# One-head cross-attention of a four-layer decoder: two sequences per step, in two column groups, with the weight products done for all sequences together

## The chip, the core and the metric

The program runs on one core of a Trainium2 chip. It is one launch that computes a whole decoder of four layers. The metric is the device time of one execution, in microseconds (us), lower is better; a run gives one time, and the median of several is quoted. The profile is of one execution.

Engines are named as in the profile: PE is TensorE (PEld its weight loads), DVE is VectorE, ACT is ScalarE, POOL is GpSimd, SP is the engine that issues the DMAs. PSUM is the matmul output memory, eight banks of 512 float32 per partition.

## What is computed around the change

The last cross-attention of the decoder has one head. `x` is 32 sequences of 56 tokens, 128 wide; the context is 32 sequences of 1500 rows, 96 wide, all float32.

```python
def _L3_xattn_ref(query, key, value, Wq, bq, Wk, bk, Wv, bv):
    q = jnp.einsum('bqd,dh->bqh', query, Wq) + bq
    k = jnp.einsum('bkd,dh->bkh', key, Wk) + bk
    v = jnp.einsum('bkd,dh->bkh', value, Wv) + bv
    scores = jnp.einsum('bqh,bkh->bqk', q, k)
    weights = jax.nn.softmax(scores, axis=-1)
    return jnp.einsum('bqk,bkh->bqh', weights, v)
...
x = x + _L3_xattn_ref(_layernorm(x, axis=-1), ctx_768, ctx_768, L3_xattn_Wq, L3_xattn_bq, ...)
```

Both kernels use that the key weight can be applied to the queries and the value weight to the averages, so that no key or value is ever built: with a column of ones added to the context (DA = 97 columns, the bias being one more row of the weights), scores = (q Wk) ctx, the softmax numerators average the context rows, the column of ones gives their sum, and the 97-wide average goes through Wv at the end.

## The kernel before

The decoder runs its twelve steps one after the other; between steps every engine passes a barrier. Activations are held in SBUF with the 128 features on the partitions and all 32 x 56 = 1792 tokens along the free axis; `ch(c)` is one of four chunks of 448 tokens.

`split_cross` (L1303) is a cross-attention step. It normalizes `x` while it loads its weights, forms all queries (`project_q`), and calls the attention for its number of heads: `cross_attention16` for 16, `cross_attention` (L647) for 4 and for 1. With one head it then adds the result `o` to `x` with one DVE instruction over all 1792 tokens (L1329).

`cross_attention` with nheads = 1 works on one sequence at a time, 32 times. Everything is written out by engine; an engine runs its own list in order and waits on semaphores. For sequence b:

- SP loads the context twice: as columns (`ctx_t`, 96 x 1500, L750) and as rows (`ctx_r`, 125 x 12 x 97, in two DMAs of 112 and 13 partitions, L755). Two buffers of each: the columns of b wait until the scores of b - 2 are done, the rows of b until the sums of b - 2 are.
- PE passes the 56 queries through Wk (L795), and ACT moves them out of PSUM (L889, `q_ctx`).
- PE forms the scores in three chunks of 500 context rows (L806), into PSUM banks 0 to 2, on 56 of 128 partitions.
- DVE takes the maximum of each chunk (L959) and of the three (L962); ACT writes exp(score - max) for 1500 columns (L909, `probs`).
- PE turns the probabilities, 12 blocks of 125 context rows (L819, with a 72 x 72 identity since the block is padded to 72 partitions); ACT moves two thirds (L902) and DVE one third (L969) into `probs_t`.
- PE sums the context rows with them, 12 accumulated products with 56-column weights (L838); DVE divides (L949, L952, `averages`).
- PE turns the averages (L845), ACT moves them (L917), PE passes them through Wv (L849), DVE copies the output (L932).

The step is software-pipelined. On PE one step is: Wv of b - 3, Wk of b + 1, scores of b, turn of b - 1, turn of the averages of b - 2, sums of b - 1. The scores of b wait for the exp of b - 1, since there is one set of score banks:

```python
                    if since(b, 1) or t >= 1:
                        pe.wait_ge(exp_done, b * NT + t)
                    for c in range(3):
                        pe.matmul(k.bank(c, 0, K3, p1=RT), qp[:, par, t * RT:(t + 1) * RT],
                                  cx.t[:, par, c * K3:(c + 1) * K3], start=True, stop=True).then_inc(score_ready, 1)
```

Before the first step POOL fills the row of ones, `probs` and `averages` (L762 to L767), and PE waits for all three.

A float32 matmul of the source is two MATMUL records in the trace (with two weight loads); a transpose is one.

Two other places of the program are used for comparison: the four-head step, which runs the same `cross_attention` code with 112 score rows, and `cross_attention16` and `self_attention`, some of whose products write to separate groups of 32 or 64 output partitions (L1146: four groups of 32, `self_attention` L448: two groups of 56 that start at partitions 0 and 64).

Of the kernel before, what the change touches and what calls it, by code (L numbers as in the profile page):

```python
# [13 lines left out]
ALU = mybir.AluOpType  # L14
ACT = mybir.ActivationFunctionType
AX = mybir.AxisListType
# [5 lines left out]
NB = 32  # L22
S = 56
T = NB * S
NCH = 4
CH = T // NCH
# [6 lines left out]
NK = 1500  # L33
DC = 96
KT = 12
KW = NK // KT
DA = DC + 1
# [7 lines left out]
def ch(c):  # L45
    return slice(c * CH, (c + 1) * CH)
# [40 lines left out]
@contextmanager  # L87
def signals(nc, *names, settle=False):

    st = ExitStack()  # L90
    turn = "_b" if WAITING and WAITING[-1][1] == "" else ""
    sems = [st.enter_context(nc.semaphore(n + turn)) for n in names]
    yield sems
    if settle:
        with nc.Block() as block:
            @block.gpsimd
            def _(pool):
                for s in sems:
                    pool.sem_clear(s)
    else:  # L100
        for s in sems:
            nc.gpsimd.sem_clear(s)
    while WAITING:
        WAITING.pop()[0].close()
    if settle:
        st.close()
    else:
        WAITING.append((st, turn))
# [105 lines left out]
def norm_and_load(k, loads):  # L214

    layer_norm(k, k.x, k.xn, loads=loads)
# [10 lines left out]
def add_projection(k, weight, src, bias=None):  # L227

    nc = k.nc
    with signals(nc, "out_ready", "summed") as (out_ready, summed), nc.Block() as block:  # L230
        @block.tensor
        def _(pe):
            project(pe, k, 0, weight, src, out_ready)

        @block.vector
        def _(dve):
            own = Chain(dve, summed)
            for c in range(NCH):
                dve.wait_ge(out_ready, c + 1)
                if bias is None:  # L240
                    own(dve.tensor_tensor(k.x[:, ch(c)], k.x[:, ch(c)], k.bank(c), ALU.add))
                else:
                    own(dve.scalar_tensor_tensor(out=k.x[:, ch(c)], in0=k.bank(c), scalar=bias, in1=k.x[:, ch(c)],
                                                 op0=ALU.add, op1=ALU.add))
# [69 lines left out]
def since(b, back):  # L314

    return not isinstance(b, int) or b >= back
# [18 lines left out]
def before(b, ahead):  # L335

    return not isinstance(b, int) or b + ahead < NB
# [282 lines left out]
def project_q(k, wq, q, scale, bias=None):  # L620

    nc = k.nc
    with signals(nc, "q_ready", "moved") as (q_ready, moved), nc.Block() as block:
        @block.tensor
        def _(pe):
            project(pe, k, 0, wq, k.xn, q_ready)

        @block.vector
        def _(dve):
            own = Chain(dve, moved)  # L630
            for c in range(NCH):
                dve.wait_ge(q_ready, c + 1)
                if bias is None:
                    own(dve.tensor_scalar(q[:, ch(c)], k.bank(c), scale, None, ALU.mult))
                else:
                    own(dve.tensor_scalar(q[:, ch(c)], k.bank(c), bias, scale, ALU.add, ALU.mult))
# [663 lines left out]
                finish(NB - 1)  # L1300


def split_cross(k, name, nheads, bias):  # L1303

    nc = k.nc
    q, o = k.w[0], k.w[1]
    with ExitStack() as st:
        wt = k.sb(st, "xa_w", [D, 2, D])
        wka = k.sb(st, "xa_wk", [D, DA])
        wva = k.sb(st, "xa_wv", [DA, D])  # L1310
        vec = k.sb(st, "xa_b", [D, 2])
        norm_and_load(k, [
            (wt[:, :, :], k.dram[name + "_w"]),
            (wka[:, :], k.dram[name + "_wk"]),
            (wva[:, :], k.dram[name + "_wv"]),
            (vec[:, :], k.dram[name + "_b"])])
        scale = (D // nheads) ** -0.5 if nheads > 1 else 1.0
        project_q(k, wt[:, 0, :], q, scale, vec[:, 0:1] if bias else None)
        if nheads == HEADS:
            cross_attention16(k, q, wka[:, :], wva[:, :], o)  # L1320
        else:
            cross_attention(k, nheads, q, wka[:, :], wva[:, :], o)
        if nheads > 1:
            add_projection(k, wt[:, 1, :], o, vec[:, 1:2])
        else:
            with signals(nc, "summed") as (summed,), nc.Block() as block:
                @block.vector
                def _(dve):
                    dve.tensor_tensor(k.x[:, :], k.x[:, :], o[:, :], ALU.add).then_inc(summed, 1)  # L1329
                    dve.wait_ge(summed, 1)  # L1330


def top2_mask(own, dve, l, lower, greater, equal, rank, mask):
# [1308 lines left out]
def decoder(nc, dram, out):  # L2642
    with ExitStack() as st:
        k = Core(nc, st, dram)
        load_constants(k)
        steps = {0: retention, 1: film_conv_layer, 3: causal_attention, 4: lambda k: split_cross(k, "L1x", 4, False),
                 7: lambda k: split_cross(k, "L2x", 16, True), 10: lambda k: split_cross(k, "L3x", 1, True),
                 2: lambda k: mixture(k, "L0f", 9, ACT.Gelu_apprx_tanh, "gates_l0"),
                 5: lambda k: mixture(k, "L1f", 8, ACT.Relu, "gates_l1"),
                 6: delta_rnn, 8: encoder_mixture, 9: rope_attention, 11: scaled_linear}  # L2650
        for n in STAGES:
            steps[n](k)
        store_result(k, out)
# [130 lines left out]
```

## Time and profile before

| | |
|---|---|
| median of 3 runs | 4521.15 us (4514.38 to 4531.15) |
| the profiled execution's own time | 4518.71 us |
| its span | 4516.9 us |
| mean granted clock of TensorE | 0.914 |
| busy share over the span | PE 84%, PEld 53%, DVE 53%, ACT 41%, POOL 30% |
| DMA | 165.23 MB, mean 37 GB/s |

How to read it: the time is the median of whole executions; the span is that of the one execution that was profiled, from its first to its last instruction, and 1.8 us shorter than that execution's own time. Positions such as 4231.89 are us from the start of the span. The one-head step is only a part of it, near the end. A clock of 1.00 is 2.4 GHz, 0.50 is 1.2 GHz. Busy time of overlapping matmuls of one group is counted once.

### The profile page before, as it was taken

The numbers are of one execution on the slowest core, as the hardware profiler recorded it, in microseconds if no ns is written. First come the engines' busy times: TensorE is split into PE (matmuls) and PEld (weight loads), VectorE is DVE, ScalarE is ACT, GpSimd is POOL, SyncE is SP. The second block draws the span as 40 slices with busy tenths as digits, with TensorE's granted clock in tenths as the row PEclk, the third lists the DMA queues.
The fourth block names the chain that finished last, engine by engine and source line by source line (L and its number), as shares of the span: only waits on it lengthen the run. The fifth ranks groups of instructions, "written<-read, shape, count | busy, mean of one in ns | idle before, by whom it ended". The sixth has DMA issues, their size and how long they took to land. (4 is left out here: it accounts for less than half of the span.)

```text
span 4516.9 us, 80079 instructions
## 1 busy us (share of the span) xinstructions
PE 3809.9 (84%) x29403; PEld 2392.3 (53%) x29403; DVE 2384.6 (53%) x5038; ACT 1859.9 (41%) x2848; POOL 1362.4 (30%) x860
## 2 busy tenths in 40 slices
PE   6998982379879997996996999999999777786898
PEld 2676761135457775443553565555555444453565
DVE  3778766622455554127992555555553554455443
ACT  4665640134443443444312344444343444554333
POOL 0554540000110000004660767666676211121100
PEclk7999985689989999998996999999998888997999
DMA  1222210001012331110000000000000000000354
GB/s 52 67 68 58 70 42 0 0 31 64 16 39 83 86 89 41 74 39 0 1 1 23 17 20 15 20 15 20 15 20 1 8 7 7 7 0 5 80 150 110
DMA packets 51589, 165.23 MB, mean 37 GB/s; under 512 B 18842, under 2 KB 20701, under 8 KB 51341
## 3 DMA queue, kind: packets, MB, share of 16 engines
q1 hardware_dynamic: 51469, 163.69, 12.6%
q8 instruction: 68, 1.11, 0.1%
q14 instruction: 52, 0.43, 0.0%
HBM read 162.41 MB, written 1.22 MB: 36 GB/s over the span
## 5 line engine op out<-in xcount | busy, mean ns | idle before, releaser
L1257 DVE TENSOR_REDUCE max_parts<-ps 112x3 f32<-112x1500 f32 x256 | 440.6, 1721 | 516.3 <-PE ps L1107 516.3
L1051 POOL TENSOR_TENSOR added_probs<-added_probs,probs_t 125x1792 f32<-125x1792 f32 x128 | 509.7, 3982 | 56.7 <-ACT probs_t L1234 47.2
L1234 ACT ACTIVATE probs_t<-ps 125x1792 f32<-125x1792 f32 x192 | 319.7, 1665 | 475.9 <-PE ps L1133 475.9
L1107 PE MATMUL ps<-keys_t,q_masked 32*112 32x500 f32 x1536 | 286.4, 632 | 54.3 <-DVE max_parts L1257 41.5
L1130 PE MATMUL ps<-q_masked,keys_t 32*125 32x224 f32 x3072 | 302.0, 375 | 3.0 <-ACT neg_max_rows L1227 0.5
L397 POOL MEMSET vin<- 128x64 f32 x6 | 0.9, 153 | 972.3 <-SPq L365 972.3
L2174 POOL TENSOR_SCALAR scores<-scores,top 112x1500 f32<-112x1500 f32 x32 | 178.1, 5566 | 308.3 <-DVEq L2399 308.3
L1507 ACT ACTIVATE hidden<-ps,expert_w 128x448 f32<-128x448 f32 x272 | 172.4, 635 | 239.5 <-PE ps L1478 216.8
L806 PE MATMUL ps<-ctx_t,q_ctx 97*112 97x500 f32 (+1 forms) x576 | 266.5, 600 | 4.7 <-ACT q_ctx L889 2.8
L1133 PE MATMUL ps<-neg_max_rows,ones 1*125 1x224 f32 x3072 | 265.4, 356 | 0.0
L1914 POOL TENSOR_TENSOR faded<-state,work 128x256 f32<-128x256 f32 x112 | 125.5, 1121 | 446.6 <-issue 353.1
L959 DVE TENSOR_REDUCE max_parts<-ps 112x1 f32<-112x500 f32 (+1 forms) x288 | 194.4, 675 | 118.9 <-PE ps L806 112.7
L1478 PE MATMUL ps<-x_norm,expert_w 128*128 128x448 f32 x544 | 220.3, 549 | 15.6 <-DMA expert_w<-in_L0f_e 8.0
L838 PE MATMUL ps<-ctx_r,probs_t 125*112 125x97 f32 (+1 forms) x2304 | 232.7, 257 | 0.1
L1130 PEld LDWEIGHTS ps<-q_masked,keys_t 32*125 32x125 f32 x3072 | 174.3, 185 | 97.3 <-issue 49.6
L838 PEld LDWEIGHTS ps<-ctx_r,probs_t 125*112 125x112 f32 (+1 forms) x2304 | 221.3, 162 | 2.6 <-DVE probs_t L969 0.2
L1051 POOL TENSOR_TENSOR added_probs<-probs_t 125x1792 f32<-125x1792 f32 x32 | 127.5, 3985 | 292.8 <-ACT probs_t L1234 292.8
L902 ACT COPY probs_t<-ps 125x448 f32<-125x448 f32 (+1 forms) x192 | 84.3, 471 | 318.2 <-PE ps L819 315.6
L1493 PE MATMUL ps<-hidden,expert_w 128*128 128x448 f32 x544 | 215.2, 539 | 0.0
L2212 PEld LDWEIGHTS ps<-join_norm,exps 112*125 112x125 f32 x1536 | 188.2, 200 | 41.7 <-issue 40.9
L1524 DVE SCALAR_TENSOR_TENSOR gated<-ps,expert_w,gate_rows 128x448 f32<-128x448 f32 x64 | 43.8, 684 | 311.8 <-PE ps L1493 311.8
L2375 DVE MAX8 candidates<-scores 112x8 f32<-112x75 f32 x1280 | 182.7, 223 | 26.7 <-issue 17.1
(420 smaller groups left out, 7774.3 us busy)
## 6 DMA issues: line engine op xcount, KB each, us to landing
ctx_t<-in_ctx_t SPq DMA_DIRECT2D x96, 562.5 KB, 4.7
ctx_r<-in_ctx_r SPq DMA_DIRECT2D x96, 509.2 KB
ctx_cols<-in_ctx_t SPq DMA_DIRECT2D x32, 562.5 KB, 4.2
gate_rows<-gates_l SPq DMA_DIRECT2D x16, 896.0 KB, 5.3
ctx_r<-in_ctx_r SPq DMA_DIRECT2D x96, 59.1 KB
expert_w<-in_L0f_e SPq DMA_DIRECT2D x9, 514.5 KB, 3.4
expert_w<-in_L1f_e SPq DMA_DIRECT2D x8, 514.5 KB, 3.6
enc_ff<-in_L2f_ff SPq DMA_DIRECT2D x4, 514.5 KB, 3.3
```

What stands on the lines that cost most here:

```text
L806: pe.matmul(k.bank(c, 0, K3, p1=RT), qp[:, par, t * RT:(t + 1) * RT], cx.t[:, par, c * K3:(c + 1) * K3], start=True, stop=True).then_inc(s ...
L838: mm = pe.matmul(k.bank(SUM_BANK, 0, DA, p1=RT), pt[:, pb, kt, :], cx.r[:, cpar, kt, :], start=(kt == 0), stop=(kt == KT - 1))
L959: own(dve.tensor_reduce(mxp[:, pb, c:c + 1], k.bank(c, 0, K3, p1=RT), AX.X, ALU.max))
L1051: pool.tensor_tensor(added[:, :, :, :], before, pt[:, u % 3], ALU.add).then_inc(units_added, 1)
L1107: mm = pe.matmul(k.bank(MAX_BANK + i % 3, 0, K3, p1=R), qm[group(g), par, at:at + R], kt[group(g), par, c * K3:(c + 1) * K3], start=True, ...
L1130: pe.matmul(k.bank(S_BANK + g, 256 * j, 256 * j + GS, p1=KW), kt[group(g), par, n * KW:(n + 1) * KW], qm[group(g), par, g * GS:(g + 1) * G ...
L1133: mm = pe.matmul(k.bank(S_BANK + g, 256 * j, 256 * j + GS, p1=KW), ones[32 * g:32 * g + 1, :], nrow[32 * g:32 * g + 1, par, :], start=Fals ...
L1234: act.activation(pt[:, u % 3], score_banks(), ACT.Exp).then_inc(exp_done, 1)
L1257: dve.tensor_reduce(parts[:, par, 3 * w:3 * w + 3], k.ps[0:R, MAX_BANK:MAX_BANK + 3, 0:K3], AX.X, ALU.max).then_inc(tops_read, 1)
L1478: pe.matmul(k.bank(f), w1(par, f), k.xn[:, ch(c)], start=True, stop=True).then_inc(up_ready, 1)
L1493: mm = pe.matmul(k.bank(4 + c % 2), w2(par, f), hid[:, c % 2, f, :], start=(f == 0), stop=(f == FC - 1))
L2212: mm = pe.matmul(k.bank(6 + n // KB, (n % KB) * S, (n % KB + 1) * S, p1=KW), ex[:, par, t, n * KW:(n + 1) * KW], joinn[:, par, t, :], star ...
```

## The change

With one head, `split_cross` now calls a new function, `cross_attention1`, which handles a pair of sequences n = 0 to 15 per step.

- The two sequences of a pair stand in partitions 0 to 55 and 64 to 119 (`SP` = 64, `RG` = 120). Scores (L1396) and sums (L1426) are issued for one sequence and the other in turn, into the same banks at output partitions 0 and 64. The turn of the probabilities (L1410), of the averages (L1434), the maximum, the exp and all moves handle both sequences in one instruction.
- The maximum over all three banks is one DVE instruction (`maximum`), which waits for the last of the six score products.
- All queries pass Wk ahead of the loop, in four products of 448 tokens, moved by one ACT copy into `work2`; POOL stages two sequences of it per step (`qst`). The averages of all sequences are kept in `work3` and pass Wv behind the loop, in four products of 448 tokens (L1456), each of which DVE adds to `x`. The add over all tokens in `split_cross` is gone.
- SP loads two sequences at a time, into two buffers of two sequences each; the loads of the first two pairs are issued at once.

```diff
+def cross_attention1(k, qf, wka, wva):
...
+    TURN_BANK, SUM_BANK, AVG_BANK = 3, 6, 7
+    qp, pv = k.w[2], k.w[3]
...
+                def body(i, par, n):
+                    if before(n, 2 + NB - NP):
+                        sp.wait_ge(scores_ready, n + 1)
+                        sp.sem_inc(sp_turns, 1)
+                        load_columns(n + 2, par)
+                        sp.wait_ge(sum_ready, n + 1)
+                        sp.sem_inc(sp_turns, 1)
+                        load_rows(n + 2, par)
+                for n in range(2):
+                    load_columns(n, n)
+                    load_rows(n, n)
+                over_later_pairs(sp, body, NP)
...
+                pool.memset(cxt[DC:DA, :, :, :], 1.0).then_inc(ones_set, 1)
+                pool.wait_ge(ones_set, 1)
+                pool.wait_ge(qp_moved, 1)
+                over_later_pairs(pool, body, NP)
...
+                def scores(i, n, par):
+                    pe.wait_ge(ctx_t_in[par], i * 32 + 32)
+                    pe.wait_ge(qp_staged, n + 1)
+                    if since(n, 1):
+                        pe.wait_ge(exp_done, n)
+                    for c in range(3):
+                        for a in range(2):
+                            mm = pe.matmul(k.bank(c, 0, K3, p0=SP * a, p1=SP * a + S), qst[:, par, a, :],
+                                           cxt[:, par, a, c * K3:(c + 1) * K3], start=True, stop=True)
+                    mm.then_inc(scores_ready, 1)
...
+                        for j in range(TB):
+                            kt = c * TB + j
+                            mm = pe.transpose(k.bank(TURN_BANK + c, j * RG, (j + 1) * RG, p1=KW),
+                                              p[:, par, kt * KW:(kt + 1) * KW], k.ident[0:RG, 0:RG])
...
+                            for a in range(2):
+                                mm = pe.matmul(k.bank(SUM_BANK, 0, DA, p0=SP * a, p1=SP * a + S), pt[:, par, kt, lanes(a)],
+                                               cxr[:, par, a, kt, :], start=(kt == 0), stop=(kt == KT - 1))
...
+                def body(i, par, n):
+                    scores(i, n, par)
+                    if since(n, 1):
+                        turn(n - 1, 1 - par)
+                    if since(n, 2):
+                        turn_averages(n - 2, par)
+                    if since(n, 1):
+                        total(i * 64 if par == 0 else i * 64 + 64, n - 1, 1 - par)
+                for c in range(NCH):
+                    mm = pe.matmul(k.bank(TURN_BANK + c, p1=DA), wka, qf[:, ch(c)], start=True, stop=True)
+                mm.then_inc(qp_ready, 1)
...
+                pe.wait_ge(at_moved, NP)
+                for c in range(NCH):
+                    pe.matmul(k.bank(c), wva, pv[0:DA, ch(c)], start=True, stop=True).then_inc(out_ready, 1)
...
+                act.copy(qp[0:DA, :].rearrange("p (c n) -> p c n", c=NCH),
+                         k.ps[0:DA, TURN_BANK:TURN_BANK + NCH, 0:CH]).then_inc(qp_moved, 1)
...
+                    own(dve.tensor_reduce(mxp[:, :], k.ps[0:RG, 0:3, 0:K3], AX.X, ALU.max))
...
+                for c in range(NCH):
+                    dve.wait_ge(out_ready, c + 1)
+                    own(dve.tensor_tensor(k.x[:, ch(c)], k.x[:, ch(c)], k.bank(c), ALU.add))
...
-        else:
-            with signals(nc, "summed") as (summed,), nc.Block() as block:
-                @block.vector
-                def _(dve):
-                    dve.tensor_tensor(k.x[:, :], k.x[:, :], o[:, :], ALU.add).then_inc(summed, 1)
-                    dve.wait_ge(summed, 1)
```

How the order on PE changes, first one sequence of the one-head step before, late in the step (a transpose is printed as MATMUL with `ident`; xN is N of the source's products):

```order
L795 MATMUL ps<-work,xa_wk 97x56
L806 MATMUL ps<-ctx_t,q_ctx 56x500 x3
L819 MATMUL ps<-ident,probs 125x72 x12
L845 MATMUL ps<-ident,averages 97x72
L838 MATMUL ps<-ctx_r,probs_t 56x97 x12
L849 MATMUL ps<-averages_t,xa_wv 128x56
```

and then the last pair of the changed kernel up to the end of its step:

```order
L1396 MATMUL ps<-ctx_cols,q_staged 56x500 x6
L1410 MATMUL ps<-ident,probs 125x120 x12
L1434 MATMUL ps<-ident,averages 97x120
L1426 MATMUL ps<-ctx_rows,probs_t 56x97 x24
L1410 MATMUL ps<-ident,probs 125x120 x12
L1434 MATMUL ps<-ident,averages 97x120
L1426 MATMUL ps<-ctx_rows,probs_t 56x97 x24
L1434 MATMUL ps<-ident,averages 97x120
L1456 MATMUL ps<-work,xa_wv 128x448 x4
```

Per pair there are as many score and sum products as before for two sequences, half as many transposes, and no product with a weight; those come once, four at a time.

On SP, one sequence in the loop before (ISA and REGISTER_ALU are address and wait work):

```order
L749 REGISTER_ALU
L750 ISA
L750 DMA ctx_t<-in_ctx_t 96x1500
L755 ISA
L755 DMA ctx_r<-in_ctx_r 112x1164
L755 ISA
L755 DMA ctx_r<-in_ctx_r 13x1164
```

and one pair in the loop of the changed kernel:

```order
L1349 ISA
L1349 DMA ctx_cols<-in_ctx_t 96x1500
L1349 ISA
L1349 DMA ctx_cols<-in_ctx_t 96x1500
L1355 ISA
L1355 DMA ctx_rows<-in_ctx_r 112x1164
L1355 ISA
L1355 DMA ctx_rows<-in_ctx_r 13x1164
L1355 ISA
L1355 DMA ctx_rows<-in_ctx_r 112x1164
L1355 ISA
L1355 DMA ctx_rows<-in_ctx_r 13x1164
```

The same DMAs of the same shapes are issued, two sequences together; none is saved.

## Rows read from the trace of the kernel before

**Rows 1.** Windows: the middle of the one-head step (busy us of each engine, clock, DMA share, GB/s)

```profile
4300.00:4400.00 100.00, 91.86 (x612) 61.40 (x611) 40.90 (x104) 31.08 (x65) 0.00 (x0) 1.00 0.57 151
```

**Rows 2.** Timeline of PE, one sequence of that step (start us, us, what)

```profile
4347.05 0.37 PE L795 MATMUL ps<-work,xa_wk 128*97 x2 [0.62 <-DVE work L932]
4347.35 2.72 PE L806 MATMUL ps<-ctx_t,q_ctx 97*56 97x500 f32 x6
4350.00 1.53 PE L819 MATMUL ps<-ident,probs 72*125 72x72 f32 x12
4351.37 0.25 PE L845 MATMUL ps<-ident,averages 72*97 72x72 f32 x1
4351.55 2.23 PE L838 MATMUL ps<-ctx_r,probs_t 125*56 125x97 f32 x24
4353.70 0.43 PE L849 MATMUL ps<-averages_t,xa_wv 97*128 97x56 f32 x2
4354.75 0.37 PE L795 MATMUL ps<-work,xa_wk 128*97 x2 [0.62 <-DVE work L932]
```

**Rows 3.** Timeline: the step's first load and first scores, its last add

```profile
4231.89 0.33 SPq L750 DMA_DIRECT2D ctx_t<-in_ctx_t  x1
4239.02 5.14 PE L806 MATMUL ps<-ctx_t,q_ctx 97*56 97x500 f32 x6
...
4489.63 2.02 DVE L1329 TENSOR_TENSOR x_res<-x_res,work 128x1792 f32<-128x1792 f32 x1 [0.32 <-PEq L696]
```

**Rows 4.** Timeline of PE: products in four and in two column groups

```profile
2906.72 0.96 PE L1146 MATMUL ps<-probs_t,values 125*32 125x224 f32 x16
...
4206.47 1.01 PE L448 MATMUL ps<-v_rows,probs_t 128*56 128x18 f32 x32 [0.43 <-ACT work L559]
```

**Rows 5.** Timeline: the four-head step, same code with 112 rows

```profile
1500.13 1.46 PE L819 MATMUL ps<-ident,probs 112*125 112x112 f32 x12
1500.76 0.97 ACT L902 COPY probs_t<-ps 125x448 f32<-125x448 f32 x2 [2.60 <-PE ps L819]
1501.62 1.52 ACT L909 ACTIVATE probs<-ps,neg_max 112x1500 f32<-112x1500 f32 x1
1501.63 0.62 DVE L969 COPY probs_t<-ps 125x448 f32<-125x448 f32 x1 [0.43 <-PE ps L819]
```

**Rows 6.** Costliest groups of the page: the maximum over three banks

```profile
L1257 DVE TENSOR_REDUCE max_parts<-ps 112x3 f32<-112x1500 f32 x256 | 440.6, 1721 | 516.3 <-PE ps L1107 516.3
```

**Rows 7.** DMA issues of the one-head step: xcount, KB each, us to landing

```profile
ctx_t<-in_ctx_t SPq DMA_DIRECT2D x32, 562.5 KB, 5.5
ctx_r<-in_ctx_r SPq DMA_DIRECT2D x32, 509.2 KB
ctx_r<-in_ctx_r SPq DMA_DIRECT2D x32, 59.1 KB
```

**Rows 8.** Windows: two sequences' loads at once, and 128-partition weight loads (columns: Rows 1)

```profile
4233.00:4241.00 8.00, 3.05 (x7) 1.50 (x8) 0.02 (x1) 0.41 (x2) 4.48 (x3) 0.54 0.99 255
...
1000.00:1050.00 50.00, 50.00 (x134) 25.27 (x133) 10.47 (x16) 21.97 (x35) 0.00 (x0) 1.00 0.16 58
```

**Rows 9.** Timeline: 448-token products at full and at half clock, POOL's fill

```profile
4220.23 1.88 PE L171 MATMUL ps<-work,avg 128*128 128x448 f32 x4
4225.69 4.94 PE L222 MATMUL ps<-x_norm,xa_w 128*128 128x448 f32 x8 [3.57 <-PEq L159]
...
4232.04 2.59 POOL L762 MEMSET ctx_t<- 1x3000 f32 x1 [34.20 <-POOLq L623]
```

**Rows 10.** Costliest groups of the page: an ACT pass over 1792 columns

```profile
L1234 ACT ACTIVATE probs_t<-ps 125x1792 f32<-125x1792 f32 x192 | 319.7, 1665 | 475.9 <-PE ps L1133 475.9
```

**Rows 11.** Second sequence's scores, and the clock of a window in them (columns: Rows 1)

```profile
4246.81 4.39 PE L806 MATMUL ps<-ctx_t,q_ctx 97*56 97x500 f32 x6 [2.34 <-ACT q_ctx L889]
...
4248.00:4250.00 2.00, 2.00 (x4) 0.62 (x3) 0.72 (x2) 0.00 (x0) 0.00 (x0) 0.50 0.00 0
```

**Rows 12.** Groups by form: weight loads of the sums in the one-head step

```profile
L838 PEld LDWEIGHTS ps<-ctx_r,probs_t 125*56 125x56 f32 x768 | 64.9, 129 | 2.4
```

More of the change, by code:

```diff
@@ L1320, in split_cross @@
             cross_attention16(k, q, wka[:, :], wva[:, :], o)
+        elif nheads > 1:
+            cross_attention(k, nheads, q, wka[:, :], wva[:, :], o)
         else:
-            cross_attention(k, nheads, q, wka[:, :], wva[:, :], o)
+            cross_attention1(k, q, wka[:, :], wva[:, :])
         if nheads > 1:
             add_projection(k, wt[:, 1, :], o, vec[:, 1:2])
-        else:
-            with signals(nc, "summed") as (summed,), nc.Block() as block:
-                @block.vector
-                def _(dve):
-                    dve.tensor_tensor(k.x[:, :], k.x[:, :], o[:, :], ALU.add).then_inc(summed, 1)
-                    dve.wait_ge(summed, 1)
 def top2_mask(own, dve, l, lower, greater, equal, rank, mask):
```

156 lines of the change are left out of this document (added).

## The prediction

> **What bounds the step now.** I read the page for the whole program, then the windows over the end of the span, then PE's timeline there, then the DMA issues. Only the one-head step is touched; in the profile it runs from its first load at 4231.89 to the end of the add over all tokens, 4489.63 + 2.02 = 4491.65 [rows 3]. That is 259.8 us of the 4516.9. In its middle PE is busy 92% at full clock, DMA engines 57% at 151 GB/s, DVE 41%, ACT 31% [rows 1]: PE sets the pace. The timeline shows one sequence from 4347.05 to 4354.75, 7.70 us [rows 2]: scores 2.7, turn 1.4, turn of averages 0.2, sums 2.2, Wv 0.4, Wk 0.3, and one wait of 0.62 for DVE's copy of the last output. The reader should see that nothing else of note is idle time: 7.1 of 7.7 us is PE work. Two sequences cost 15.4 us.
>
> **PE work of a pair after the change.** Scores: a product of 500 columns is two records. Before, three products took 2.7 us. Now there are six, alternating between output partitions 0 and 64. The question is whether two column groups run side by side. No row shows it for this shape, so I bound it. Fully serial: twice 2.65, 5.3 us. Fully side by side: 2.7 us. Nearest rows: 16 records in four groups of 32 columns, 224 columns each, took 0.96 us [rows 4]; one after the other, at the rate of the scores (2.72 us for six records of 500 columns, so 0.45 us each, 0.20 us for 224 columns), they would take 3.2 us. So column groups do overlap, with 125 rows in use, more than threefold. I take 2.7. Sums: 48 records of 97 columns instead of 24. Serial: 2 x 2.15 = 4.3 us; side by side: 2.2 us, if the weight loads keep up. 32 records with the same 56-column weights in the same two groups took 1.01 us, 0.03 us each [rows 4], so 48 loads fit into 1.5 us, less than 2.2. I take 2.2. Turn: 12 transposes of 120 instead of 72 rows; with 112 rows the same twelve took 1.46 us [rows 5], against 1.53 with 72. I take 1.5, for two sequences instead of one. Turn of averages 0.3. Wk and Wv are gone from the loop. Sum: 2.7 + 1.5 + 0.3 + 2.2 = 6.7 us per pair, against 15.4.
>
> Do the others let PE do it? ACT: two copies of 480 columns (448 took 0.49 each), one exp of 1.52 (it doesn't depend on the rows: 112 rows here) [rows 5] and a small copy, 2.8 us. DVE: the maximum over three banks is one instruction of 1.72 [rows 6], then the short one over its three parts, some 0.2, a copy of 0.62 [rows 5], and the division, 0.5, together 3.0 us. The tightest loop is scores, maximum, exp, next scores: 2.7 + 0.1 + 1.72 + 0.2 + 1.52 + 0.2 = 6.4 us, because the single maximum now waits for the last chunk instead of following each. It is just under PE's 6.7, so it costs nothing as long as scores stay at 2.7. DVE's copy of the last third of `probs_t` queues behind the maximum, and is done about 2.8 us after the scores; PE wants it 3.2 us after them. Covered too.
>
> **The load becomes the bound.** One sequence is 562.5 + 509.2 + 59.1 = 1130.8 KB [rows 7], 1.158 MB; a pair is 2.316 MB, all 32 are 37.05 MB. At 6.7 us per pair this would be 346 GB/s. The step's own start shows what these very transfers reach when two sequences are queued at once: 255 GB/s over 8 us with the DMA engines busy 99% [rows 8]. The loop's middle agrees: 151 at a share of 0.57 scales to 265. So a pair takes 2.316 / 0.255 = 9.1 us of DMA, above PE's 6.7, and PE will wait some 2.4 us for columns in each pair. Is the queue kept full? The first two pairs are issued at once. The columns of n + 2 are issued when the scores of n are done, the rows of n + 2 when the sums of n are; those come at scores 2.7 + turn 1.5 + averages 0.3 + sums 2.2 = 6.7 us after the start of the scores of n + 1, so with issue and first byte (0.8 us, from the 5.5 us to landing of a 0.576 MB load [rows 7] less its share of the bandwidth, at most) at 7.5 us, and the queue would run dry at 9.1 less a landing delay of some 0.5. It stays fed, with 1 us to spare.
> The Trainium skill, "DMA: Bandwidth & Descriptors", section Specifications, gives about 358 GB/s as the limit of HBM per core. By that the whole load would take 37.05 / 0.358 = 103 us, an estimate, and PE would stay the bound. The trace disagrees, with 255 GB/s at a share of 0.99; I go by the trace.
>
> **The sum.** Time from the first load issue:
> - first bytes at 0.5, then 37.05 MB at 255 GB/s, 145.3: last rows at 145.8. The last columns are half a pair (4.5) earlier, 141.3, seen at 141.6.
> - from there PE: scores of pair 15 2.7, turn and averages 1.8, sums of pair 14 2.2, turn and averages 1.8, sums of pair 15 2.2 (its rows are in by then): 152.3. Division 0.6, turn 0.4, copy 0.3: 153.6.
> - four Wv products over 448 tokens. Four records took 1.88 us at full clock, eight 4.94 mostly at half clock [rows 9]: eight take 3.2, plus the last add, a quarter of the 2.02 [rows 3] and its wait, 0.7: 157.5. This replaces the add of 2.02 and its barrier.
> - the start is hidden. Four Wk products (3.2 to 4.9 us), an ACT pass of 1792 columns (1.67 [rows 10]) and POOL's staging (0.3) end about 6 us after the first load; POOL fills 6000 elements where 3000 took 2.59 [rows 9], 5.2 us, beside it. The first columns take 0.5 + 4.5. First scores at about 6 instead of 7.1 [rows 3], and nothing later hangs on them but the third load, queued behind 18 us of data. If this cover were gone, it would cost about 1 us.
> - clock: a wait of 2.34 us ahead of the second sequence's scores was followed by half clock, and those scores took 4.39 instead of 2.7 us [rows 11]. PE's new waits are of this length. When the clock halves the waits vanish and the work gets denser, so it can't pile up, but it uses the 1 us of slack that keeps the queue fed. Bounds: nothing, and 1.7 us (what it cost there) in each of 16 pairs, 27 us. I take 0.15 us per pair, nearer to nothing since most of it falls into the wait for data: 2.5.
>
> 160 us instead of 259.8: 99.8 saved. The profiled execution took 4518.7, so 4418.9; the median shown is 2.4 us above it, so **4421 us**.
>
> **Rivals.**
> *The load is faster (chance 0.17).* For it: 128-partition loads move 58 GB/s at a share of 0.16, which scales to 362 [rows 8], so the engines can do more; with a deep queue these may too. Against: 255 was measured with several queued. At 337 GB/s or more PE is the bound: first scores at 6, 15 x 6.7 = 100.5, then 15.9 to the end as above, 122 us, 4384. At 290 GB/s: 127.8 + 0.5 + 11.7 = 140, 4401. The 358 GB/s of the page named above would give the 4384.
> *Column groups don't overlap (0.07).* Then a pair is 5.3 + 1.5 + 0.3 + 4.3 = 11.4 us: 6 + 15 x 11.4 + 22.7 = 200, 4461. Against it is the L1146 row.
> *PE's waits halve the clock and starve the queue (0.12).* Period about 10.5 instead of 9.1: 22 us more, 4443. For it [rows 11]; against, a denser PE gets the clock back.
> *Slower (0.03).* Place: sums and scores. If the weights of one column group can't load while the other's product runs, each of the 60 records of a pair takes its load (0.13 us [rows 12]) and its full length (0.25 for a lone short one [rows 2], 0.6 for 500 columns): 48 x 0.38 + 12 x 0.73 + 1.8 = 28.8 us per pair, and 54 instead of 15.9 at the end: 6 + 15 x 28.8 + 54 = 492, 232 more than before, 4753. It decides from a period of about 15 us on, where 15 periods and the longer end fill the 259.8. Against: 0.03 us per record with just such weights [rows 4].
> The Trainium skill, "TensorEngine Tiling (Array Packing)", section Tiling Modes, says that changing the tiling mode drains the engine. Here the mode changes four times per pair. If a drain costs one short product's length, 0.25 us [rows 2], that is 1 us per pair: inside PE's wait for data in my sum, 16 us more in the first rival.
>
> **Numbers.** My forecast (4405 to 4435: 240 to 265 GB/s moves it by -5 to +9) has 0.60, the rivals 0.17, 0.07, 0.12 and 0.03, the rest 0.01 no change. Range 4390 to 4443: it leaves out the PE-bound end of the first rival, the serial case and the slower one. A measurement of this kernel tells about 0.5%, 23 us, from no change. Faster by more than that 0.96, within it 0.01, slower 0.03.
>
> **What would show it.** Right: DMA share near 1 and about 255 GB/s through the step, a period of 9.1 us, PE busy about three quarters, waiting for `ctx_cols`; score groups of 2.7 us, sums of 2.2, turn 1.5; the step 155 to 165 us long. Wrong: PE busy over 90% (faster load or serial groups, told apart by scores of 2.7 or 5.3), or clock 0.5 in long stretches.

## The result, and the profile after

| | before | after |
|---|---|---|
| median, same chip and same set | 4526.15 us (4514.38 to 4545.03, 4 runs) | 4455.21 us (4451.72 to 4462.1, 4 runs) |
| profiled execution's time, span | 4518.71, 4516.9 us | 4451.72, 4449.9 us |
| mean granted clock | 0.914 | 0.905 |
| busy: PE, PEld, DVE, ACT, POOL | 84, 53, 53, 41, 30% | 83, 52, 52, 41, 31% |
| the one-head step, first load to end of last add | 259.8 us | 193.3 us |

The ratio is 0.9844, 95% interval 0.9825 to 0.9863: faster by 71 us, where 100 were forecast, and 12 us above the range of 4390 to 4443. The step itself became 66 us shorter. It starts at different places in different executions (4226 to 4258 in the runs below) because of the stages before it, and the traced execution isn't always near the median (e2's took 4431.23, e5's 4447.89 us), so below I compare the lengths of the step beside the medians.

SP, PE and DVE at the step's two ends in the changed kernel (start us, us, what), against [rows 3]:

```profile
4233.20 1.01 SPq L1349 DMA_DIRECT2D ctx_cols<-in_ctx_t  x2
4233.24 3.22 PE L1445 MATMUL ps<-work,xa_wk 128*97 128x448 f32 x8 [1.31 <-PEq L623]
4240.95 4.96 PE L1396 MATMUL ps<-ctx_cols,q_staged 97*56 97x500 f32 x12 [4.49 <-DMA ctx_cols<-in_ctx_t]
...
4422.49 3.27 PE L1456 MATMUL ps<-work,xa_wv 97*128 97x448 f32 x8 [0.34 <-ACT work L1477]
4424.36 2.12 DVE L1537 TENSOR_TENSOR x_res<-x_res,ps 128x448 f32<-128x448 f32 x3 [0.20 <-PE ps L1456]
```

The first load is issued at 4233.20, and the last add ends at 4426.48. The Wk products run beside the load, as forecast, at their 3.2 us; the first scores come at 7.75 us, not 6, and wait for their columns. The Wv products take 3.3 us, where the sum had 3.2.

The loop, PE's timeline over one cycle of two pairs, against [rows 2]:

```profile
4297.34 5.26 PE L1396 MATMUL ps<-ctx_cols,q_staged 97*56 97x500 f32 x12 [6.16 <-DMA ctx_cols<-in_ctx_t]
4302.52 2.87 PE L1410 MATMUL ps<-ident,probs 120*125 120x120 f32 x12
4305.19 0.40 PE L1434 MATMUL ps<-ident,averages 120*97 120x120 f32 x1
4305.53 2.88 PE L1426 MATMUL ps<-ctx_rows,probs_t 125*56 125x97 f32 x48
4308.24 2.68 PE L1396 MATMUL ps<-ctx_cols,q_staged 97*56 97x500 f32 x12
4310.85 1.57 PE L1410 MATMUL ps<-ident,probs 120*125 120x120 f32 x12
4312.26 0.27 PE L1434 MATMUL ps<-ident,averages 120*97 120x120 f32 x1
4312.45 2.23 PE L1426 MATMUL ps<-ctx_rows,probs_t 125*56 125x97 f32 x48
4320.90 5.26 PE L1396 MATMUL ps<-ctx_cols,q_staged 97*56 97x500 f32 x12 [6.21 <-DMA ctx_cols<-in_ctx_t]
```

The second pair of the cycle is within 0.1 us of the forecast's terms: 2.68, 1.57, 0.27, 2.23. The first follows a wait of 6.16 us and takes about twice as long. Two pairs take 4320.90 - 4297.34 = 23.56 us, where 2 x 9.1 = 18.2 were forecast; the last three cycles take 20.0 to 21.5. What the DMAs do meanwhile, first SP's issues, then windows (PE busy, PEld, DVE, ACT, POOL, granted clock, DMA share, GB/s):

```profile
4308.66 1.86 SPq L1355 DMA_DIRECT2D ctx_rows<-in_ctx_r  x4
4310.81 0.85 SPq L1349 DMA_DIRECT2D ctx_cols<-in_ctx_t  x2
4314.94 1.86 SPq L1355 DMA_DIRECT2D ctx_rows<-in_ctx_r  x4
4317.44 0.86 SPq L1349 DMA_DIRECT2D ctx_cols<-in_ctx_t  x2
```

```profile
4233.70:4408.30 174.60, 123.57 (x1047) 73.19 (x1047) 45.75 (x74) 40.43 (x57) 9.14 (x17) 0.76 0.85 213
4286.00:4304.00 18.00, 11.84 (x88) 6.55 (x85) 4.39 (x6) 2.92 (x5) 0.55 (x2) 0.70 1.01 247
4297.00:4304.00 7.00, 6.66 (x19) 2.79 (x20) 1.37 (x1) 0.25 (x1) 0.28 (x1) 0.50 1.03 241
4305.00:4309.00 4.00, 4.00 (x55) 3.26 (x56) 1.08 (x3) 1.71 (x3) 0.00 (x0) 0.76 0.02 9
```

How to read this. Call the pair whose scores start at 4297.34 A. After the wait the clock is 0.50, and A's scores, the turn and the sums of A - 1 last until 4308.4. The rows of A + 1 wait for those sums and are issued at 4308.66, 11.3 us after A's scores began. The columns of A + 2 wait only for A's scores, which ended at 4302.6, but they are written behind the rows in SP's list, and go out at 4310.81, 8 us after they could have. In between the queue runs empty: a share of 0.02 over 4305 to 4309, beside 1.01 to 1.03 while there is something queued. The refill takes until 4320.90, PE waits 6.2 us for it, its clock falls, and the cycle starts again. PE waited 11 times for `ctx_cols`, 51.0 us together; the scores behind each of the nine waits of 4.5 us or more took 4.6 to 5.3 us, at or near half clock, those behind the other two, of 0.3 and 0.4 us, 2.73.

Where the miss of 193.3 - 160 = 33.3 us lies: from first to last bytes the load took 174.6 us at a mean share of 0.85, so, counted by the share, 25.8 us were without transfers, and the 148.8 us with them (37.05 MB at 249 GB/s) are 3.5 more than 145.3. The scores of pair 15 ran at half clock (5.26 us), so the step ended 18.2 us after the last bytes instead of 11.7, 6.5 more. Less the 2.5 that were set aside for the clock: 25.8 + 3.5 + 6.5 - 2.5 = 33.3.

### The profile page after: what moved, and what is told of

It reads as the page before. It is cut to its first block and busy times, and to the rows that moved or that the text cites. A ratio compares the mean times of both kernels' runs of the same rounds, so it can differ in the third digit from the quotient of the medians.

```text
span 4449.9 us, 78711 instructions
## 1 busy us (share of the span) xinstructions
PE 3714.4 (83%) x29083; PEld 2317.9 (52%) x29083; DVE 2334.1 (52%) x4867; ACT 1825.2 (41%) x2753; POOL 1365.1 (31%) x874
## 5 line engine op out<-in xcount | busy, mean ns | idle before, releaser
L2429 PE MATMUL ps<-ctx_t,q_ctx 97*112 97x500 f32 x384 | 186.3, 612 | 10.9 <-DMA ctx_t<-mask_bias 10.9
L1146 PE MATMUL ps<-probs_t,values 125*32 125x224 f32 x3072 | 189.6, 366 | 0.1
L2445 PE MATMUL ps<-join_norm,exps 112*125 112x56 f32 x1536 | 180.8, 276 | 7.0 <-POOL exps L2408 5.9
L1133 PEld LDWEIGHTS ps<-neg_max_rows,ones 1*125 1x125 f32 x3072 | 182.9, 187 | 1.0
L806 PE MATMUL ps<-ctx_t,q_ctx 97*112 97x500 f32 x384 | 175.3, 593 | 2.3 <-ACT probs L909 1.9
```

The costliest lines, as they stand in the source:

```text
L1133: mm = pe.matmul(k.bank(S_BANK + g, 256 * j, 256 * j + GS, p1=KW), ones[32 * g:32 * g + 1, :], nrow[32 * g:32 * g + 1, par, :], start=Fals ...
L1146: mm = pe.matmul(k.bank(P_BANK, 0, GS, p0=32 * g, p1=32 * g + 32), v[:, par, n, group(g)], pt[:, u % 3, g, j, :], start=(n == 0), stop=(n ...
L2429: mm = pe.matmul(k.bank(3 * t + c, 0, K3, p1=R), qp[:, par, t * R:(t + 1) * R], cx.t[:, par, c * K3:(c + 1) * K3], start=True, stop=True)
L2445: mm = pe.matmul(k.bank(6 + n // KB, (n % KB) * S, (n % KB + 1) * S, p1=KW), ex[:, par, t, n * KW:(n + 1) * KW], joinn[:, par, t, :], star ...
```

## The experiments

All edits are to the changed kernel, but those of e9 to e11, which put bare loads in the place of the one-head attention in the kernel before. The ratio is to the kernel before in the same set, with its 95% interval where several runs were made. "Step" is the length by the trace, as above; "loads" runs from the first load's issue to the first instruction of the next step.

| run | median us (n) | ratio | step us | share, GB/s of a long window |
|---|---|---|---|---|
| after | 4455.21 (4) | 0.9844 (0.9825 to 0.9863) | 193.3 | 0.85, 213 |
| e1_order | 4426.56 (4) | 0.9797 (0.9765 to 0.9829) | 168.5 | 1.01, 235 |
| e2_fill | 4442.74 (4) | 0.9826 (0.9798 to 0.9854) | 175.8 | 0.94, 230 |
| e3_rows4 | 4451.43 (4) | 0.9846 (0.9815 to 0.9877) | 182.8 | 1.02, 230 |
| e4_noload | 4383.43 (4) | 0.9694 (0.9667 to 0.9722) | 123.6 | none |
| e5_order_fill | 4424.62 (5) | 0.9779 (0.9749 to 0.9808) | 171.2 | 1.01, 234 |
| e6_both4 | 4436.86 (4) | 0.9796 (0.9765 to 0.9828) | 174.5 | 1.02, 232 |
| e7_noload_serial | 4393.49 (1) | | 142.0 | none |
| e8_first_alone | 4471.14 (1) | | 188.0 | |
| e9, e10, e11 (loads alone) | 4429.41, 4420.67, 4420.31 (1 each) | | loads 154.1, 155.7, 158.4 | 1.01, 245; 1.02, 243; 1.02, 240 |
| e12_two_queues | 4428.43 (4) | 0.9796 (0.9765 to 0.9826) | 166.3 | 0.99, 236 |

**The order of SP's list.**

```diff
                         load_columns(n + 2, par)
-                        sp.wait_ge(sum_ready, n + 1)
+                    if since(n, 1) and before(n, 1 + NB - NP):
+                        sp.wait_ge(sum_ready, n)
                         sp.sem_inc(sp_turns, 1)
-                        load_rows(n + 2, par)
+                        load_rows(n + 1, 1 - par)
```

> SP issues the columns of pair n + 2 before it waits for the sums of pair n - 1, and the rows of n + 1 after them; nothing else differs. Theory Q (the DMA queue runs dry because the next columns are queued behind a wait for the sums of a pair whose sums come late): the gaps in the DMA share go, the step moves its 37.05 MB at about 250 GB/s, 148 us, and is 160 to 168 us long instead of 193, total 4422 to 4432. Rival K (half clock alone makes the step long, the queue only follows): the waits for columns stay 5 to 6 us in every second pair, total within 8 us of the changed kernel's 4455.

The rows of n + 1 go out after the same sums as before; what changes is that the columns of n + 2 now go ahead of them. SP and PE, then the window over the load:

```profile
4303.69 1.87 SPq L1355 DMA_DIRECT2D ctx_rows<-in_ctx_r  x4
4306.56 0.83 SPq L1349 DMA_DIRECT2D ctx_cols<-in_ctx_t  x2
4312.39 1.85 SPq L1355 DMA_DIRECT2D ctx_rows<-in_ctx_r  x4
```

```profile
4303.56 2.73 PE L1397 MATMUL ps<-ctx_cols,q_staged 97*56 97x500 f32 x12
...
4309.90 2.23 PE L1427 MATMUL ps<-ctx_rows,probs_t 125*56 125x97 f32 x48 [2.01 <-DMA ctx_rows<-in_ctx_r]
4314.86 4.42 PE L1397 MATMUL ps<-ctx_cols,q_staged 97*56 97x500 f32 x12 [2.72 <-DMA ctx_cols<-in_ctx_t]
```

```profile
4233.00:4391.00 158.00, 120.76 (x1110) 74.31 (x1110) 47.52 (x77) 43.10 (x61) 8.58 (x17) 0.86 1.01 235
```

The columns leave 0.3 us after the scores that free their buffer (4303.56 + 2.73 = 6.29), the rows 0.3 us after the sums. The share over the load is 1.01, although the clock still dips to a mean of 0.86 and the scores behind the wait of 2.72 us take 4.42. The step is 25 us shorter than in the change (29 by the medians), for no memory and no instruction more. The dry queue was what cost the time, and moving one wait keeps it from running dry. The rate was 235 GB/s and not the 250 that I had expected, so the step ended at the long end of what I had named. It is faster than both kernels.

**PE kept busy instead.** Five more products per pair into a score bank that is overwritten, ahead of the wait for the columns:

```diff
+                    if since(n, 1):
+                        pe.wait_ge(exp_done, n)
+                        for _ in range(5):
+                            pe.matmul(k.bank(0, 0, 256, p1=S), wka[:, 0:S], qf[:, 0:256], start=True, stop=True)
                     pe.wait_ge(ctx_t_in[par], i * 32 + 32)
```

> Five extra products of 256 columns (56 weights, 2.2 us at full clock) per pair into score bank 0 ahead of PE's wait for the columns; their results are overwritten. Rival K: PE no longer stands idle for 5 us, the clock stays at 1.00, total falls to 4425 to 4435 although PE does 35 us more work. Theory Q: the clock may improve, but the rows are still asked for after the sums and the next columns behind them, so the queue still runs dry; total 4445 to 4465.

```profile
4235.00:4391.00 156.00, 136.00 (x1189) 85.18 (x1191) 44.34 (x73) 38.81 (x56) 4.47 (x17) 0.92 0.94 230
```

Two of its rows on PE, then three windows (PE busy, granted clock, DMA share, GB/s):

```profile
4319.32 4.25 PE L1400 MATMUL ps<-ctx_cols,q_staged 97*56 97x500 f32 x12 [1.80 <-DMA ctx_cols<-in_ctx_t]
4326.51 2.55 PE L1430 MATMUL ps<-ctx_rows,probs_t 125*56 125x97 f32 x48
```

```profile
4322.00:4325.00 3.00, 3.00 (x11) 0.50 1.01 237
4325.00:4328.00 3.00, 3.00 (x36) 0.63 0.42 108
4328.00:4331.00 3.00, 3.00 (x37) 1.00 0.24 28
```

The mean clock rose from 0.76 to 0.92 and the share from 0.85 to 0.94, with 2.3 us more work per pair on PE. The order of SP's list is still the old one, and the queue still runs dry, but in the loop only behind a pair at half clock, as here, where the sums end 9.7 us after the scores began. Over 4331 to 4391, all at clock 1.00, where they end 6.5 us after, the share is 0.99 and the rate 247 GB/s. So half clock is the other half of the loop: it makes the sums late, and that drains the queue. Curing most of the clock alone gives 17 of the 25 us by the step, and 12 of the 29 by the medians (the traced execution is the fastest of the four); the total of 4443 lies between what the two theories had named.

**More row buffers.** Four buffers of rows, two of columns; the loop goes by four pairs, and rows are issued three pairs ahead, behind the columns, as in e1:

```diff
-        cxr = k.sb(st, "ctx_rows", [KW, 2, 2, KT, DA])
+        cxr = k.sb(st, "ctx_rows", [KW, 4, 2, KT, DA])
...
-                for n in range(2):
-                    load_columns(n, n)
-                    load_rows(n, n)
+                for n in range(max(CB, RB)):
+                    if n < CB:
+                        load_columns(n, n)
+                    if n < RB:
+                        load_rows(n, n)
```

> Four buffers of rows instead of two (columns still two), the rows of pair n + 3 asked for after the sums of n - 1, loop over four pairs. Theory Q: the queue always holds rows, DMA share near 1.00 throughout, total 4420 to 4432, no better than e1 by more than 5 us. Rival K: little change, 4445 to 4455. If the order of the columns alone matters and depth doesn't, it equals e1.

```profile
4276.65 5.26 PE L1413 MATMUL ps<-ctx_cols,q_staged 97*56 97x500 f32 x12 [10.77 <-DMA ctx_cols<-in_ctx_t]
```

```profile
4241.00:4397.00 156.00, 114.76 (x966) 69.10 (x966) 41.39 (x68) 37.75 (x53) 7.78 (x17) 0.77 1.02 230
```

The share was 1.02 as expected, but the time was not: 4451, like the change. A full queue isn't enough. Rows of two pairs more stand ahead of the columns of pair 2, which PE needs first; it waits 10.77 us for them. At the other end the last bytes are in at about 4404, and PE begins the scores of pair 15 only at 4406.39; the step ends some 18 us behind the last bytes, in e1 some 9. Half clock takes a part of that (the scores of pair 14 took 4.15 us), and no run separates it from the order. So the total is the one named for rival K, but with a full queue, which that rival didn't have. Besides being full, the queue has to bring first what is needed first.

**Four buffers of both** (`ctx_cols` four deep as well, otherwise e3):

> Four buffers of columns and of rows, eight pair loads issued at once, then columns of n + 4 and rows of n + 3. Theory D (a deeper queue moves the same bytes more slowly: 250 GB/s with two or three loads queued in the changed kernel, 235 in e1, 228 in e3): share 1.0 throughout, 220 to 230 GB/s, the last rows land 162 to 168 us after the first load, total 4428 to 4440, not below e1. Rival: the lower rates of e1 and e3 come from where their loads stand in the program; with every load queued early the rate is 250 and the total 4412 to 4422.

```profile
4250.00:4395.00 145.00, 112.84 (x976) 67.17 (x977) 41.29 (x69) 36.10 (x52) 9.10 (x17) 0.81 1.02 232
```

Twice the memory gives 4437 us and a step of 174.5, no better than e1's 168.5. Some 3 of these 6 us are at its start: the first scores come 10.7 us after the first load instead of 7.5, because POOL's fill of ones is twice as long (10.09 us). Two buffers are enough in the right order.

**Order and filler together** (the edits of e1 and e2):

> e1 and e2 together. If the clock costs time only through the queue that it lets run dry, it is free where the queue is full: same total as e1 (4427) within 6 us although the clock is 1.00 nearly throughout and PE does 35 us more work. If half clock has a price of its own, 4412 to 4420. If the extra work is on the path, 4435 or more.

```profile
4320.00:4400.00 80.00, 69.62 (x664) 44.43 (x664) 24.24 (x42) 21.39 (x32) 1.94 (x7) 1.00 1.02 233
```

The clock is 1.00 in this stretch and the time the same as e1's within the intervals. With the queue full neither the clock nor 35 us of added PE work (2.32 us in 15 pairs) shows beyond 3 us in the step: the load is the bound.

**PE's own pace.** The context is loaded for the first two pairs only, and all later pairs use that data:

```diff
                 def body(i, par, n):
-                    if before(n, 2 + NB - NP):
...
+                    pass
...
-                    pe.wait_ge(ctx_t_in[par], i * 32 + 32)
+                    pe.wait_ge(ctx_t_in[par], 32)
...
-                    pe.wait_ge(ctx_r_in[par], loaded)
+                    pe.wait_ge(ctx_r_in[par], 64)
```

> Leaves out all loads behind the first two pairs; every later pair works on those contexts (the output is not the reference's). Measures the PE-bound period. Both theories: 6.7 us per pair at clock 1.00, the step about 125 us, total 4385 to 4392. If PE waits for the maximum and exp instead, 7 to 8 us per pair and 4395 to 4405.

```profile
4291.07 2.73 PE L1389 MATMUL ps<-ctx_cols,q_staged 97*56 97x500 f32 x12
...
4297.44 2.73 PE L1389 MATMUL ps<-ctx_cols,q_staged 97*56 97x500 f32 x12
```

```profile
4260.00:4330.00 70.00, 70.00 (x805) 48.20 (x803) 33.14 (x55) 29.39 (x44) 3.03 (x11) 1.00 0.00 1
```

A pair takes 6.37 us with PE busy 100%, and the step 123.6 us, where the prediction had 6.7 and 122 for a kernel bound by PE. The load costs 45 us on top of that even in e1.

**Column groups one after the other.** As e4, with all products of one sequence ahead of those of the other:

```diff
-                    for c in range(3):
-                        for a in range(2):
+                    for a in range(2):
+                        for c in range(3):
...
-                        for j in range(TB):
-                            kt = c * TB + j
-                            for a in range(2):
+                        for a in range(2):
+                            for j in range(TB):
+                                kt = c * TB + j
```

> e4 (loads behind the first two pairs left out, the output is not the reference's) with the products of one column group issued before those of the other: three scores of sequence 0, then three of sequence 1; in the sums four and four. If column groups overlap only where neighbouring products alternate: scores 5.0 us instead of 2.7, sums 3.5 to 4.2 instead of 2.2, 10.4 to 10.8 us per pair instead of 6.4, total about 64 us over e4. If the engine overlaps them over longer distances, or if the speed had another cause, no change.

```profile
4288.63 2.56 PE L1419 MATMUL ps<-ctx_rows,probs_t 125*56 125x97 f32 x45
4290.95 0.63 PE L1389 MATMUL ps<-ctx_cols,q_staged 97*56 97x500 f32 x1
4291.03 0.41 PE L1419 MATMUL ps<-ctx_rows,probs_t 125*56 125x97 f32 x3
4291.41 3.15 PE L1389 MATMUL ps<-ctx_cols,q_staged 97*56 97x500 f32 x11
...
4298.41 0.63 PE L1389 MATMUL ps<-ctx_cols,q_staged 97*56 97x500 f32 x1
```

I expected this to switch the overlap off. It doesn't: a pair takes 4298.41 - 4290.95 = 7.46 us, 1.1 more than e4 and not the 10.4 to 10.8 of serial groups. The first score record even starts while sums are still running. So this edit didn't give the price of serial groups; that the groups overlap rests on the times themselves, 2.7 us for twelve score records where six took 2.7 [rows 2].

**The first columns.** SP waits for the columns of pair 0 before it issues anything else:

```diff
                     load_columns(n, n)
+                    if n == 0:
+                        sp.wait_ge(ctx_t_in[0], 32)
                     load_rows(n, n)
```

> SP waits until the columns of the first pair have landed before it issues any other load. Theory I (a load shares the engines with what was issued behind it, so that it lands late): the first scores start 5.9 to 6.3 us after the first load is issued instead of 7.8. Rival (loads land in the order of issue, 7.8 us is their own time): 7.8 again. Total not faster than the changed kernel.

```profile
4257.82 1.02 SPq L1349 DMA_DIRECT2D ctx_cols<-in_ctx_t  x2
4264.95 1.59 SPq L1355 DMA_DIRECT2D ctx_rows<-in_ctx_r  x4
```

```profile
4265.18 5.26 PE L1398 MATMUL ps<-ctx_cols,q_staged 97*56 97x500 f32 x12 [4.10 <-DMA ctx_cols<-in_ctx_t]
```

1.15 MB alone in the queue land 7.1 us after their issue. The first scores begin 7.36 us after it, against 7.75 with others behind them, so the rows of the same pair cost the columns 0.4 us at most, not the 1.5 or more of theory I; the 0.5 + 4.5 us of the sum was too short for the two loads by themselves. (It is one execution; I read nothing from its total or its step.)

**The loads alone.** The columns and the rows of each pair in turn, into four buffers of each, issued by SP; every product, exp, copy and wait of the attention is left out. 2, 4 or 8 half-pair loads (the columns or the rows of a pair) under way at once.

> Leaves the whole one-head attention out (the output is not the reference's) and only moves its 37.05 MB: columns and rows of each pair in turn, into four buffers of each, at most two half-pair loads (2.3 MB) in flight. Theory D (depth lowers the rate): 245 to 255 GB/s as far as the queue is never dry. Rival (the rate of the queue does not depend on its depth; e1 ran slower because of what the engines do meanwhile): the same rate here, in the run with four and in the run with eight in flight.

> The same with at most four half-pair loads (4.6 MB) in flight. Theory D: 235 to 245 GB/s. Rival: equal to the runs with two and with eight.

> The same with at most eight half-pair loads (9.3 MB) in flight. Theory D: 225 to 232 GB/s, 160 to 165 us. Rival: equal to the other two; if all three move 250 or more, the engines' own SBUF traffic is what slows the loads of e1 to 234.

Windows of 145 us, one of each:

```profile
4250.00:4395.00 145.00, 0.00 (x0) 0.00 (x0) 0.00 (x0) 0.00 (x0) 0.00 (x0) 0.50 1.01 245
```

```profile
4240.00:4385.00 145.00, 0.00 (x0) 0.00 (x0) 0.00 (x0) 0.00 (x0) 0.00 (x0) 0.50 1.02 243
```

```profile
4237.00:4382.00 145.00, 0.00 (x0) 0.00 (x0) 0.00 (x0) 0.00 (x0) 0.00 (x0) 0.50 1.02 240
```

245, 243 and 240 GB/s: the depth of the queue matters by 2%, and in the wrong direction; theory D's 225 to 232 for eight loads missed. With nothing but loads the step takes 154 to 158 us, so e1's 168.5 has at most 10 to 15 us left to gain for these transfers. With the attention beside it the full queue moved 230 to 236 GB/s (e1, e3, e5, e6, e12), some 4% less than alone. The attention's work isn't enough to explain it: in e2, with more work on PE and the old order of issue, the loads moved 247 GB/s over 60 us at a share of 0.99:

```profile
4331.00:4391.00 60.00, 52.82 (x505) 33.65 (x503) 18.05 (x30) 16.04 (x24) 1.39 (x5) 1.00 0.99 247
```

Nor is depth, which costs 2% alone. What the two cost together, and why, stays open.

**A second queue.** The rows are issued by ACT, at the end of its body, the columns by SP:

```diff
-                        sp.wait_ge(sum_ready, n + 1)
-                        sp.sem_inc(sp_turns, 1)
-                        load_rows(n + 2, par)
...
                         move_averages(n - 2)
+                    if since(n, 1) and before(n, 1 + NB - NP):
+                        act.wait_ge(sum_ready, n)
+                        load_rows(n + 1, 1 - par)
```

> e1 with the rows issued by ACT instead of SP, so that columns and rows stand in two queues. If both queues run on the same 16 engines, the full-queue rate stays 230 to 235 GB/s and the total within 8 us of e1's 4427; columns land earlier since they do not stand behind rows, which shortens PE's waits but not the step. If a second queue adds bandwidth, 4395 to 4415.

```profile
4240.00:4380.00 140.00, 107.23 (x989) 71.04 (x991) 43.04 (x70) 37.28 (x55) 3.88 (x14) 0.84 0.99 236
```

236 GB/s, and 4428 us: the same as e1. It takes the rows' wait from ahead of the columns in another way, and gives no bandwidth. The Trainium skill, "DMA: Bandwidth & Descriptors", section Issuing engines are not separate DMA queues, says that DMAs of all issuing engines end up on the same 16 engines; by this run, that holds.

## Why the prediction missed

- **The step that failed** is "It stays fed, with 1 us to spare", and with it the clock's term of the sum, 2.5 us. The prediction took 6.7 us from the start of one pair's scores to the end of the sums that free the next rows, and let half clock use up no more than the 1 us of slack. When A's scores begin, the rows of A and the columns of A + 1 are queued, 9.1 us of data by the forecast's own rate, and nothing more comes before the sums of A - 1: these end 11.1 us later in the trace, and the next issue is at 11.3. The share of 0.02 over 4305 to 4309 shows the gap. At full clock the sum of 6.7 holds, and so does the queue, if barely: 6.5 us and a share of 0.99 in e2.
- **A premise misread beside it**: that the columns of n + 2 are issued when the scores of n are done isn't what SP's list says. The wait for the sums of n - 1, with the rows of n + 1, stands ahead of them, and on PE those sums come after the scores of n. By this the queue lacks half a pair, 4.5 us of data, which would have covered the pair at half clock. The forecast's 1 us to spare didn't count on these columns, so the misreading alone doesn't empty the queue; it took away the reserve. e1 gives it back by moving that one wait (step 193.3 to 168.5), with pairs at half clock still in it.
- **The clock provision** was 2.5 us, 0.15 per pair, "since most of it falls into the wait for data". With a dry queue it doesn't: half-clock work lies on the path from scores to sums to the next issue. This was the third rival, given 0.12 and priced at 22 us; it cost 25.8 dry and 6.5 at the end. Its mechanism was right and its price too low, and its argument against, that a denser PE gets the clock back, holds only for every second pair: each full-clock pair ends in the next wait, of 5 to 7 us. e2 shows the clock's share by raising it, e5 shows that it costs next to nothing once the queue is full.
- **The rate** of 255 GB/s came from 8 us at the step's start. Over the whole load it was 249 while busy in the change (3.5 us), 240 to 245 alone and 230 to 236 with the attention beside a queue that never empties. In e1 that is the largest term: 37.05 MB at 235 GB/s are 157.7 us instead of 145.3. A short sample was taken for a long load.
- **The start** came at 7.75 instead of 6 us, since two column loads need 7.1 us to land (e8), not 5.0. That nothing later hangs on it is the forecast's argument; no run tests it.
- **Confirmed**: the load is the bound, by e4 (6.37 us a pair without it) and e5 (added PE work costs next to nothing). Column groups overlap: scores 2.7, sums 2.2, turn 1.5 as forecast; the serial and the slower rival, which priced them at 11.4 and 28.8 us a pair, are out. The faster load is out as well: no run moved more than 247 GB/s over 60 us or more with the engines busy all the time.
- **The two pages.** The Trainium skill, "DMA: Bandwidth & Descriptors", section Specifications, has about 358 GB/s for a core; these 96-, 112- and 13-partition loads reached 245 with nothing beside them and 247 at best, so the measurement decides. The Trainium skill, "TensorEngine Tiling (Array Packing)", section Tiling Modes, has the array drain when the mode changes. In e4 the parts of a pair, 2.73 + 1.57 + 0.27 + 2.23 = 6.80, come to more than the 6.37 that the pair takes, so the 1 us that I had allowed for drains isn't seen. (By the order of products the mode changes twice in a pair, behind the scores and ahead of the sums, not four times as the prediction says.)

e1 came out at 4427, near the forecast of 4421, but not for the forecast's reasons in each term: its load is 12 us longer, and the tail behind the last bytes (some 9 us instead of 11.7) and the clock (2.5 were set aside) take less. That the totals agree is partly luck. The forecast described a kernel whose queue stays full, and the change wasn't one.

## What to carry to other kernels

Where one engine issues all loads in order, write down for each load what stands ahead of it in the list, not only which buffer it needs: a load whose buffer is free still waits behind the wait of the one before it. Issue in the order in which the consumer frees the buffers, which is also the order of need; more buffers in another order gave a full queue and only 4 us by the medians. And take slack in a loop that waits for data at PE's half clock (11.3 us here, not 6.7), because here every wait of 4.5 us or more was followed by it, as were some of about 2 us; a rate for a long load is read from a long window.

## What the runs showed that I had not expected

- Waits and clock locked into a cycle of two pairs: wait of 6.2 us, pair at clock 0.50 (scores 5.26), pair at full clock (2.68), wait again, 23.56 us a cycle, and still 20.0 to 21.5 in the last three.
- A queue that is never empty moved 240 to 245 GB/s alone and 230 to 236 beside the attention's work, at a share of 0.99 to 1.02 in both; in e2, with the old order of issue and more work beside it, a stretch of 60 us moved 247. Share tells that engines are occupied, not how fast they move.
- Products of the two column groups overlapped even when six records of one group were issued ahead of the other's six: scores in 3.6 us (4290.95 to 4294.56) where 5.3 would be serial.
- Two 0.58 MB loads alone in the queue took 7.1 us to land; at 250 GB/s their bytes are 4.6.
